# Attention scores over 128 rows: each head's latent and rope part in one tile

## The edit

A head's latent and rope queries are put in one tile of 128 rows, Q, with the order of the two parts as in K01 for the first head and as in K10 for the second. One product over 128 rows replaces two over 64. Each query copy and each rope sum is split in two, since the two heads' parts go to different places; the rope weights' heads are swapped on the host, so that every part stays on its partitions. The scores of the first head are finished and signalled before those of the second begin.

```diff
--- before.py
+++ after.py
@@ -147,8 +147,7 @@
         blkf = small2[:, 32:64].rearrange("p (v t) -> p v t", v=2)
         SP4 = R2[:, 1024:1536].rearrange("p (v n) -> p v n", v=4)
 
-        Qn = WE[:, 0:1024].rearrange("p (u n) -> p u n", u=2)
-        Qr = WE[:, 1024:2048].rearrange("p (u n) -> p u n", u=2)
+        Q = WE[:, 0:2048].rearrange("p (u h n) -> p u h n", u=2, h=2)
         P = WE[:, 2048:4096].rearrange("p (u i k) -> p u i k", u=2, i=8)
         PT = WE[:, 4096:6144].rearrange("p (u i k) -> p u i k", u=2, i=8)
         ra = WE[:, 6144:7168].rearrange("p (u n) -> p u n", u=2)
@@ -531,7 +530,8 @@
                 act.wait_ge(s.proj_n, u + 1)
                 if u >= 2:
                     act.wait_ge(s.s_ready, 2 * u - 2)
-                nc.scalar.activation(Qn[:, u % 2, :], bank(2), ACT.Copy).then_inc(s.q_n, 1)
+                nc.scalar.activation(Q[0:64, u % 2, 0, :], bank(2)[0:64, :], ACT.Copy)
+                nc.scalar.activation(Q[64:128, u % 2, 1, :], bank(2)[64:128, :], ACT.Copy).then_inc(s.q_n, 1)
 
 
             act.wait_ge(s.ab_w, 8 * 16)
@@ -859,21 +859,16 @@
 
             def scores(u):
                 g = u // 8
-                for a in range(2):
+                pe.wait_ge(s.q_n, u + 1)
+                for a, keys in enumerate((K01, K10)):
+                    pe.wait_ge(s.q_r, 2 * u + a + 1)
                     if u >= 1:
                         pe.wait_ge(s.exp_done, 2 * u - 1 + a)
                     mm(bank(a), identb, maskb[:, 4 * g:4 * g + 4, :].rearrange("p b k -> p (b k)"), start=True, stop=False)
-                pe.wait_ge(s.q_n, u + 1)
-                for part, q in enumerate((Qn, Qr)):
-                    if part == 1:
-                        pe.wait_ge(s.q_r, u + 1)
                     for b in range(4):
-                        for a in range(2):
-                            lo = 64 * a
-                            ins = mm(bank(a)[:, b * 128:(b + 1) * 128], q[lo:lo + 64, u % 2, b * 128:(b + 1) * 128],
-                                     (K01, K10)[a ^ part][lo:lo + 64, 4 * g + b, :], start=False, stop=(part == 1 and b == 3))
-                            if part == 1 and b == 3:
-                                ins.then_inc(s.s_ready, 1)
+                        ins = mm(bank(a)[:, b * 128:(b + 1) * 128], Q[:, u % 2, a, b * 128:(b + 1) * 128], keys[:, 4 * g + b, :],
+                                 start=False, stop=(b == 3))
+                    ins.then_inc(s.s_ready, 1)
 
             def transpose_probs(u):
                 pe.wait_ge(s.p_norm, u + 1)
@@ -1199,8 +1194,10 @@
                     pool.wait_ge(gat[b % 4], 32 * (b // 4 + 1))
                 if u >= 2:
                     pool.wait_ge(s.s_ready, 2 * u)
-                tt(Qr[:, u % 2, :], ra[:, u % 2, :], rbm[:, u % 2, :], ALU.add).then_inc(s.q_r, 1)
-                pool.wait_ge(s.q_r, u + 1)
+                tt(Q[64:128, u % 2, 0, :], ra[64:128, u % 2, :], rbm[64:128, u % 2, :], ALU.add).then_inc(s.q_r, 1)
+                pool.wait_ge(s.q_r, 2 * u + 1)
+                tt(Q[0:64, u % 2, 1, :], ra[0:64, u % 2, :], rbm[0:64, u % 2, :], ALU.add).then_inc(s.q_r, 1)
+                pool.wait_ge(s.q_r, 2 * u + 2)
                 if 0 <= v + 2 < 24 and (v + 2) % 8 < 4:
                     gather(4 * ((v + 2) // 8 + 1) + (v + 2) % 8)
             rsqrt(8, 4, s.d_stats, 3, s.rstd4)
@@ -1461,7 +1458,7 @@
             def rope(u):
                 dve.wait_ge(s.proj, u + 1)
                 if u >= 2:
-                    dve.wait_ge(s.q_r, u - 1)
+                    dve.wait_ge(s.q_r, 2 * u - 2)
                 for dst, w in ((rbm, sinT), (ra, cosT)):
                     ins = tt(dst[:, u % 2, :].rearrange("p (b s) -> p b s", b=4), bank(3).rearrange("p (b s) -> p b s", b=4),
                              w.unsqueeze(1).to_broadcast([128, 4, 128]), ALU.mult)
@@ -1572,7 +1569,7 @@
                 if u < 32:
                     for a in range(2):
                         h = slice(4 * a, 4 * a + 4)
-                        dve.wait_ge(s.s_ready, 2 * u + 2)
+                        dve.wait_ge(s.s_ready, 2 * u + a + 1)
                         red(nm[:, u % 2, h], bank(a).rearrange("p (i k) -> p i k", i=4), AX, ALU.max, negate=True).then_inc(s.max_ready, 1)
                 if u < 24 and u % 8 < 4:
                     combine(4 * (u // 8 + 1) + u % 8)
@@ -1686,7 +1683,7 @@
         "x": tiles(x), "ctxd": np.ascontiguousarray(back(tiles(ctx_2048), 2).reshape(128, NT, DK, 128).transpose(3, 2, 1, 0)), "segT": t(itok_BxS_0_1023), "gates": np.concatenate([np.asarray(g_xattn), np.asarray(g_ffn)]),
         "ssm": L0_xattn_ssm_kernel, "ssmD": L0_xattn_D, "WrT": t(L0_ffn_Wr), "rbias": L0_ffn_bias,
         "Wg": L0_ffn_Wg, "Wu": L0_ffn_Wu, "Wd": L0_ffn_Wd, "sWg": L0_ffn_sWg, "sWu": L0_ffn_sWu, "sWd": L0_ffn_sWd,
-        "Wkvc": back(L1_xattn_W_kvc, 0), "Wdq": L1_xattn_W_dq, "WuqT": t(L1_xattn_W_uq), "Wqr": np.asarray(L1_xattn_W_qr).reshape(QC, H // 2, 2, R)[..., _rotation_order()],
+        "Wkvc": back(L1_xattn_W_kvc, 0), "Wdq": L1_xattn_W_dq, "WuqT": t(L1_xattn_W_uq), "Wqr": np.asarray(L1_xattn_W_qr).reshape(QC, H // 2, 2, R)[:, :, ::-1, :][..., _rotation_order()],
         "WukT": t(L1_xattn_W_uk), "Wkr": np.asarray(L1_xattn_W_kr)[:, _rotation_order()], "WuvT": t(L1_xattn_W_uv), "Wo": L1_xattn_W_o,
         "w1T": t(L1_ffn_w1), "w3T": t(L1_ffn_w3), "w2T": t(L1_ffn_w2), "constf": cf,
     }
```

## The program it belongs to

```python
kv_c = kv @ W_kvc;  q_c = q @ W_dq
q_nope = (q_c @ W_uq).reshape(b, lq, H, HD).transpose(0, 2, 1, 3)
q_rope = (q_c @ W_qr).reshape(b, lq, H, R).transpose(0, 2, 1, 3)
k_nope = (kv_c @ W_uk).reshape(b, lk, H, HD)
k_rope = kv_c @ W_kr
q_rope = _rope(q_rope, lq);  k_rope = _rope(k_rope, lk)
scores = (jnp.einsum('bhqd,bkhd->bhqk', q_nope, k_nope)
          + jnp.einsum('bhqr,bkr->bhqk', q_rope, k_rope)) * scale
scores = jnp.where(good[:, None, :, :], scores, NEG)
attn = jax.nn.softmax(scores, axis=-1)
out = jnp.einsum('bhqk,bkhd->bqhd', attn, v).reshape(b, lq, H * HD)
return out @ W_o
```

## Where the time went without the edit

| what | value |
| --- | --- |
| time, median of 3 | 605.29 us |
| the profiled execution's own time | 605.37 us |
| its span | 603.6 us |
| PE (TensorE matmul) busy | 553.3 us, 92% |
| PEld (TensorE weight load) busy | 409.8 us, 68% |
| DVE (VectorE) busy | 434.9 us, 72% |
| ACT (ScalarE) busy | 283.9 us, 47% |
| POOL (GpSimd) busy | 224.0 us, 37% |
| mean granted TensorE clock | 0.983 |

### Its profile

One profiled execution on the slowest core, in us unless ns is written; L12 is line 12 of the kernel. 1 busy time (PEld: TensorE's weight loads), 2 busy tenths in 40 slices (PEclk: granted clock), 3 DMA queues, 4 the chain that ended last, 5 costly groups with the idle time before them and its releaser, 6 DMA issues.

```text
span 603.6 us, 11802 instructions
## 1 busy us (share of the span) xinstructions
PE 553.3 (92%) x4078; PEld 409.8 (68%) x4078; DVE 434.9 (72%) x1055; ACT 283.9 (47%) x876; POOL 224.0 (37%) x327
## 2 busy tenths in 40 slices
PE   0899899969999998679999999999999998999996
PEld 0677678547888765457677777777777677775554
DVE  4799997895764447798678765787658877457764
ACT  2711313503433325256777556665674665425552
POOL 3767882266555507364146212652113110000000
PEclk9999998979999999799999999999999999999999
DMA  7992101827777652010001000113000000000011
GB/s 230 338 310 75 36 18 45 222 68 217 214 210 210 122 136 71 0 53 18 2 22 52 1 1 20 36 47 112 1 1 2 2 2 1 2 0 15 31 36 61
DMA packets 40209, 45.90 MB, mean 76 GB/s; under 512 B 11470, under 2 KB 33304, under 8 KB 40152
## 3 DMA queue, kind: packets, MB, share of 16 engines
q1 hardware_dynamic: 29176, 28.11, 15.3%
q0 software_dynamic: 3792, 10.36, 7.2%
q10 hardware_dynamic: 7184, 6.69, 3.3%
HBM read 32.67 MB, written 12.48 MB: 75 GB/s over the span
## 4 chain that ended last, share of the span: by engine, by line
PE 74%; DVE 13%; ACT 5%; DMA 4%; issue 4%; POOL 1%; DVEq 0%; ACTq 0%; POOLq 0%
PE PS L873 9%; PE PS L903 8%; PE PS L795 7%; PE PS L652 6%; PE PS L979 5%; PE PS L894 5%; PE PS L854 4%; PE PS L883 4%; PE PS L856 4%; PE PS L811 3%; PE PS L993 3%; PE PS L671 2%; PE PS L865 2%; ACT WE L576 2%; DVE AR L1380 2%
## 5 line engine op out<-in xcount | busy, mean ns | idle before, releaser
L576 ACT ACTIVATE WE<-PS,R 128x128 f32<-128x128 f32 x256 | 89.9, 377 | 87.1 <-DVE R L1576 87.1
L1202 POOL TENSOR_TENSOR WE<-WE 128x512 f32<-128x512 f32 x32 | 46.7, 1458 | 152.6 <-PE PS L873 139.2
L873 PEld LDWEIGHTS PS<-AR,WE 64*128 64x128 f32 x1024 | 61.2, 192 | 12.1 <-issue 9.4
L652 PE MATMUL PS<-AR 128*128 128x336 f32 (+1 forms) x192 | 52.7, 427 | 18.3 <-DMA AR<-Z 13.7
L873 PE MATMUL PS<-AR,WE 64*128 64x128 f32 x1024 | 67.4, 283 | 0.0
L1166 POOL DMA_INDIRECT XN<-Xn,tok x47 | 44.7, 951 | 36.3 <-PE PS L780 30.7
L652 PEld LDWEIGHTS PS<-AR 128*128 128x128 f32 x192 | 36.9, 199 | 30.2 <-issue 20.9
L576 ACT ACTIVATION_READ_ACCUMULATOR WE<-PS,R 128x1 f32 x256 | 55.4, 216 | 0.0
L1117 POOL TENSOR_TENSOR AR<-CT 128x224 f32<-128x224 f32 (+6 forms) x105 | 47.3, 487 | 12.6 <-PE PS L652 12.6
L795 PE MATMUL PS<-WE,XN 128*128 x188 | 49.9, 388 | 1.7 <-ACT XN L507 1.4
L1576 DVE TENSOR_REDUCE R<-PS 128x4 f32<-128x512 f32 x64 | 41.1, 684 | 11.2 <-PE PS L873 10.7
(11 more groups left out here) (203 smaller groups left out, 1184.3 us busy)
## 6 DMA issues: line engine op xcount, KB each, us to landing
YG<-XN ACTq DMA_DIRECT2D x47, 128.0 KB, 3.3
X<-in_x SPq DMA_DIRECT2D x4, 512.0 KB, 6.3
AR<-Z SPq DMA_DIRECT2D x4, 512.0 KB, 10.5
WE<-in_Wd SPq DMA_DIRECT2D x1, 2048.0 KB, 13.2
Xn<-XN SPq DMA_DIRECT2D x16, 128.0 KB, 1.7
AR<-in_Wo SPq DMA_DIRECT2D x1, 2048.0 KB, 9.9
Xm<-X SPq DMA_DIRECT2D x32, 64.0 KB
X<-Xm SPq DMA_DIRECT2D x8, 256.0 KB, 3.7
```

The source lines that it names most:

```text
L576: ins = nc.scalar.activation(P[:, u % 2, i, :], bank(a)[:, b * 128:(b + 1) * 128], ACT.Exp, bias=nm[:, u % 2, i:i + 1], accum_out=rs[:, u ...
L652: ins = mm(dst, T[:, h, (lo - k) * 128:(lo - k + 1) * 128], kv[:, h % 2, k, n0:n0 + n], start=(k == 0), stop=(k == lo))
L873: ins = mm(bank(a)[:, b * 128:(b + 1) * 128], q[lo:lo + 64, u % 2, b * 128:(b + 1) * 128], (K01, K10)[a ^ part][lo:lo + 64, 4 * g + b, :], ...
L1202: tt(Qr[:, u % 2, :], ra[:, u % 2, :], rbm[:, u % 2, :], ALU.add).then_inc(s.q_r, 1)
```

## Forecast, written ahead of the run

TensorE was taken to set the time in about 26 of 32 steps, with VectorE and ScalarE sharing the last six. 605.3 us less 3.6 gained plus 1.3 lost at the start gave 603.0 us, range 598 to 608.

## On the chip

About level: a run takes 0.38% less time than it did.

The changed kernel takes 603.21 us (median of 20, 599.98 to 606.29) beside 605.44 us for the kernel before on the same chip (median of 20): a ratio of 0.9962, interval 0.9945 to 0.998, so some 2.3 us less. The profiled execution spans 601.3 us beside 603.6 us.

What follows compares the result with a forecast made beforehand.

Steps and rivals of the forecast that it cites:

- what the products themselves gain: TensorE's scores: eight 128-row products at 1.79 us replace sixteen half-height ones at 1.99 us, gaining 0.20 us a step.
- the gain of a step: Steps hanging on TensorE: 0.20 us less 0.06 us, so 0.14 us in each of about 26 steps, 3.6 us gained.
- second change between mask and products: TensorE's scores: a second change between bf16 mask and fp32 products, estimated to cost 0.06 us a step.
- what is given back: GpSimd's gather loop at the start: two steps grow by some 1.3 us each, 1.3 us or more lost net.
- The step that failed: Steady steps: both sums end about 3 us after the releasing scores, next scores begin about 4 us after, so hidden.
- the wait at u=2: Scores of u=2 before the change: 3.57 us, of which 1.58 us was taken as waiting in the middle.
- the first bank's early end: Last six steps, where VectorE and ScalarE share the chain: nothing put down for the first bank's earlier maximum.
- The rival: Five first sums each lengthen the gather loop by 1.3 us, steady gain vanishes: 609.8 us; slower by over 0.5% given 0.22.

## Review

### Why the prediction was right, and which of its terms were not

**The outcome.** The forecast was 603.0 us, range 598 to 608; measured 603.21 us beside 605.44 us before. The small gain is the rest of two large terms. With the products of 128 rows alone (one whole copy and one whole sum a step, heads mixed up) the kernel took 0.9718 of the time before, some 17 us less; with the splits alone 1.0082, some 5 us more. Together they give 0.9962, since the second rope sum costs more when the products are faster: left out of the changed kernel, the ratio was 0.9778, 11 us below the changed kernel. This second sum is the main cause that so little of the gain was left. Some 6 of its 11 us came back, with both sums kept, when the gathers were spread and one sum was taken from behind the landing (0.9861); the other 5 stayed.

**Right: what the products themselves gain.** The forecast took eight full products to replace sixteen half-height ones at 1.79 us for 1.99, a gain of 0.20 and not half, since half-height neighbours already overlap. In the trace the products went from 1.98 to 1.79 us. With the half-height products ordered so that neighbours lie on the same rows they took 3.43 us a step and the kernel 646.12 us, which shows that the overlap was there.

**Mis-sized: the gain of a step.** The forecast took 0.06 us off for a second change between mask and products and arrived at 0.14 us in each of 26 steps, 3.6 us. The steps in which TensorE sets the time shrank by 0.40 us, 8.12 to 7.72 and 6.34 to 5.94; they were u=5 to 7 and 12 to 26, which gained 6.4 us. There was no cost for the second change (7.72 us with the masks together or apart), and 0.10 us each were gained at the way into and out of the half-height mode, which the forecast had not looked for. The second of these could be read before the change: the projection behind the half-height products took 0.96 us and its twin right after it 0.86.

**Mis-sized: what is given back.** The forecast saw GpSimd's loop of sums, gather and landing at the start, said that two steps grow by 1.3 us each, and put down a net loss of 1.3 us; from the steady steps on it took both sums to be hidden. Measured: the first five steps lost 3.4 us, and u=8 to 11 lost 1.9 us more where they should have gained. There the loop takes 7.4 us, of which the sums are 2.8, and the step 5.94; only long steps, 7.72 us, have room for it, and there the forecast was right. The step that failed is that it asked whether the two sums end before the next scores, which was so in the step it looked at, and not whether a whole round with the gather fits into the shortest step. When the gathers were spread and one sum taken from behind the landing, the ratio fell to 0.9861, which shows the loop at work. The two errors, 2.8 us more gained where TensorE sets the time and 4.0 us more lost, nearly cancelled: that the forecast came within 0.2 us is luck.

**Misread: the wait at u=2.** The forecast took the 3.57 us of the scores of u=2 as 1.99 us of work and 1.58 us of waiting for the rope sum. There was no such wait. In the kernel before that sum ended at 266.48 us and the products began at 268.92; TensorE was busy in all of the 3.6 us, at a granted clock of 0.53, near the lower of its two levels (1.2 GHz of 2.4). Waits for the sum did come with the change, 2.90 us ahead of the scores of u=1 and 0.99 us at u=2, and they cost more than their length: behind the one of 2.90 us and another of 3.20 us the granted clock was 0.56 and 0.52, and 2.8 us went to the slower clock, beside 1.6 us before. So some 1.2 of the 3.4 us that the first five steps lost are the clock. With the second sum left out it stayed at 1.00 there.

**Missed: VectorE beside GpSimd.** In the steps with a gather the second sum runs while VectorE adds the gathered rows. The second of the two additions went from 540 to 1152 ns on average, VectorE's busy time from 434.9 to 446.7 us, and TensorE waited 3.20 us for a row that stood behind such additions on VectorE. With the second sum left out VectorE was busy for 433.8 us and that wait was 1.03 us. With the gathers spread and one sum taken from behind the landing, the chain that ended last ran over additions of 1.38 us, in rounds of 6.98 us beside a short step of 5.94. How the 5 us that were left divide between this and the rest was not measured.

**Missed: the first bank's early end.** The forecast put nothing down for the maximum that can start earlier. With the products alone the ratio is 0.9718 when the first head's scores are finished before those of the second begin, and 0.9812 when the heads' products alternate; 2.7 us of it are seen in the attention, 1.6 in the steps of u=27 to 29. In the changed kernel the second query copy takes about 1 us of this back there (27.45 us with it, 26.42 without).

**The rival.** The strongest way to the other side was 609.8 us: each of the five first sums lengthens the gather loop by 1.3 us, and the steady gain vanishes in waits for GpSimd or ScalarE. The first condition, a longer loop, did hold; the second held only in part, at u=8 to 11, while the 15 steps u=12 to 26 kept 5.5 us.

### What to carry to other kernels

Splitting an instruction by partitions doubles its time on GpSimd and ScalarE, so a layout that helps TensorE should be charged with whole instructions elsewhere, and a loop that holds a DMA's landing should be laid against the shortest step, not the average one. Where a loop is too long, an earlier start gives little (1.9 us of the attention here); what shortens it is to take something from behind the landing. Two contractions of 64 rows that add up to one result belong in one tile of 128 rows, but if they already alternate between the halves of the array, expect a tenth of their time and the two changes of mode, not half. And a time in the chain that is longer than usual is not yet a wait: look at the granted clock of its stretch first.

### What the runs showed of the hardware

- A rope sum on GpSimd takes 1.26 us over 64 rows of 512, as over 128 rows; ScalarE's copy from PSUM 0.60 and 0.63 us.
- Sixteen half-height fp32 products of 128 columns take 3.43 us on one half of the array and 1.98 us alternating; eight of full height 1.79 us. Going into the half-height mode and out of it cost 0.10 us each.
- After TensorE had waited for 2.90 and 3.20 us its granted clock was 0.56 and 0.52, near the lower level of 1.2 GHz, and the work of a step's scores took 3.78 us instead of 2.22.
- A VectorE addition with two inputs in SBUF takes 0.485 us alone and 1.37 us beside GpSimd's sums, and a sum of 1.26 us up to 2.3 us beside VectorE. The Trainium skill, SBUF — State Buffer, "SBUF: two separate sides", says that these two engines share a pair of ports as an exclusive lock, held for a whole instruction, with VectorE needing it for two SBUF inputs against a GpSimd instruction that reads SBUF. The trace agrees in kind: the addition grew by 0.9 us, most of a sum, and VectorE's read of PSUM beside them stayed at 0.68 us.
